# New instruction orders on four engines of an attention-and-FP4 block

### What does this kernel compute?

```python
k = k / jnp.maximum(jnp.linalg.norm(k, axis=-1, keepdims=True), 1e-12)
gamma, lam = sigmoid(Wg * k + bg), sigmoid(Wl * k + bl)
rho = (1.0 - lam) * gamma
S = rho_col * S + (1.0 - rho_col) * outer(v_t, k_t)     # scan over t
y_t = einsum('bhv,bhvk->bhk', q_t, S)
x = layernorm(x + y @ Wo.T)

def fp4_linear(x, w):          # scale = max(|block of 16|) / 6, values to the FP4 grid
    return einsum('bsk,nk->bsn', fp4_quant_dequant(x), fp4_quant_dequant(w))
h = silu(fp4_linear(x, w_gate)) * fp4_linear(x, w_up)
x = layernorm(x + fp4_linear(h, w_down))
```

### Which lines change?

No operation of the computation is added, taken away or resized. The lists of calls of TensorE, ScalarE, VectorE and GpSimd are put in new orders from a plan in which VectorE and GpSimd exclude each other at times. `keep_warm(2, 4)` and the wait ahead of it go, so that products of zeros are left at three places. `centre` gets one more wait, since `exp_grow` may now come behind `exp_fall`. Excerpts of each list:

```diff
@@ TensorE, opening @@
             k_proj(1, 1)
+            scores(0, 0, 1)
             sum_squares(1, 1)
-            scores(0, 0, 1)
+            scores(0, 0, 0)
             q_proj(1, 1)
+            v_proj(1, 1)
             k_proj(2, 0)
-            scores(0, 0, 0)
-            v_proj(1, 1)
+            scores(1, 1, 0)
+            scores(1, 1, 1)
             sum_squares(2, 0)
...
@@ TensorE, seam @@
             turn_x(2, 0)
             gate(2, 0)
             up(2, 0)
-            pe.wait_ge(S["x_copied"], 3)
-            keep_warm(2, 4)
             turn_x(3, 1)
...
@@ ScalarE, opening @@
             copy_v(0, 0)
+            copy_q(0, 0)
+            exp_lam(0, 0)
             exp_gam(0, 0)
-            exp_lam(0, 0)
-            copy_q(0, 0)
             square_k(1, 1)
             log_decay(0, 0)
             log_ss(1, 1)
             root_k(1, 1)
+            cross(0, 0, 1)
+            cross(0, 0, 0)
+            copy_q(1, 1)
+            exp_rho(0, 0)
...
             def centre(g, p):
+                after(dve, "grow_done", g)
                 after(dve, "fall_done", g)
...
@@ VectorE, opening @@
-            norm_k(0, 0)
             max_w()
             pad_w()
+            norm_k(0, 0)
+            mask(0, 0, 1)
+            invert_w()
             scan(0, 0)
+            mask(0, 0, 0)
+            norm_k(1, 1)
             tail(0, 0)
-            norm_k(1, 1)
-            mask(0, 0, 1)
+            norm_w()
+            mark(0, 0)
             middle(0, 0)
-            mark(0, 0)
+            gaps(0, 0)
             centre(0, 0)
-            invert_w()
             write(0, 0)
...
@@ VectorE, seam @@
-            mean_w()
+            norm_x1(5, 1)
+            write(7, 1)
             product(0, 0)
             residual(6, 0)
             max_h(0, 0)
-            norm_x1(5, 1)
+            statistics(6, 0)
+            max_x(2, 0)
             product(1, 1)
-            max_x(2, 0)
+            pad(2, 0)
             max_h(1, 1)
-            pad(2, 0)
+            invert_x(2, 0)
             max_x(3, 1)
...
@@ VectorE, later pairs @@
+            scale(7, 1)
+            norm_h(5, 1)
             sum_x(7, 1)
-            scale(7, 1)
             round_x(7, 1)
-            norm_h(5, 1)
             product(6, 0)
             max_h(6, 0)
+            sum_h(5, 1)
             max_x(8, 0)
             pad(8, 0)
-            sum_h(5, 1)
...
@@ GpSimd @@
             grow_u(2, 0)
-            quantise_w()
             sum_logs(4, 0)
+            grow_u(3, 1)
             root_var(1, 1)
-            grow_u(3, 1)
             sum_logs(5, 1)
             grow_u(4, 0)
             root_var(2, 0)
+            quantise_w()
             sum_logs(6, 0)
...
             round_h(6, 0)
             quantise_h(6, 0)
+            root_out(4, 0)
+            quantise_x(10, 0)
+            round_h(7, 1)
+            quantise_h(7, 1)
             root_out(5, 1)
-            round_h(7, 1)
-            quantise_x(10, 0)
-            quantise_h(7, 1)
-            root_out(6, 0)
             quantise_x(11, 1)
```

More of the change, by code:

```diff
@@ L588, in _ @@
             sum_squares(5, 1)
+            y_sums(2, 0)
             v_proj(4, 0)
-            y_sums(2, 0)
             q_proj(5, 1)
-            scores(4, 0, 1)
             o_proj(2, 0)
             k_proj(6, 0)
+            turn_u(3, 1)
+            scores(4, 0, 1)
             scores(4, 0, 0)
-            turn_u(3, 1)
-            v_proj(5, 1)
             sum_squares(6, 0)
             y_sums(3, 1)
+            v_proj(5, 1)
+            q_proj(6, 0)
             scores(5, 1, 1)
-            q_proj(6, 0)
+            scores(5, 1, 0)
             o_proj(3, 1)
@@ L624, in _ @@
             y_sums(6, 0)
+            turn_down_weight()
             up(0, 0)
+            turn_x(1, 1)
             o_proj(6, 0)
-            turn_x(1, 1)
             gate(1, 1)
@@ L672, in _ @@
             turn_x(8, 0)
+            gate(8, 0)
+            turn_h0(5, 1)
             turn_h1(5, 1)
-            turn_h0(5, 1)
-            gate(8, 0)
             up(8, 0)
@@ L694, in _ @@
             up(11, 1)
+            turn_x(12, 0)
             down(8, 0)
-            turn_x(12, 0)
+            gate(12, 0)
+            turn_h0(9, 1)
             turn_h1(9, 1)
-            turn_h0(9, 1)
-            gate(12, 0)
             up(12, 0)
+            turn_x(13, 1)
             down(9, 1)
-            turn_x(13, 1)
             gate(13, 1)
+            turn_h0(10, 0)
             turn_h1(10, 0)
-            turn_h0(10, 0)
             up(13, 1)
@@ L1000, in _ @@
+            exp_lam(1, 1)
+            exp_anchor(0, 0)
+            square_k(2, 0)
+            exp_fall(0, 0)
+            exp_grow(0, 0)
+            exp_gam(1, 1)
+            cross(1, 1, 1)
+            log_ss(2, 0)
+            log_decay(1, 1)
             root_k(2, 0)
             square_w()
+            copy_u(0, 0)
+            copy_q(2, 0)
+            exp_gam(2, 0)
+            square_k(3, 1)
             exp_lam(2, 0)
-            cross(1, 1, 1)
-            copy_u(0, 0)
-            exp_gam(2, 0)
+            exp_rho(1, 1)
@@ L1006, in _ @@
+            log_decay(2, 0)
+            log_ss(3, 1)
             copy_v(2, 0)
-            square_k(3, 1)
-            log_decay(2, 0)
-            copy_q(2, 0)
             exp_anchor(1, 1)
-            exp_rho(1, 1)
-            exp_grow(1, 1)
-            log_ss(3, 1)
             root_k(3, 1)
             exp_fall(1, 1)
+            exp_grow(1, 1)
             exp_rho(2, 0)
-            exp_gam(3, 1)
+            copy_q(3, 1)
+            square_k(4, 0)
             cross(1, 1, 0)
             exp_lam(3, 1)
-            square_k(4, 0)
+            exp_gam(3, 1)
@@ L1021, in _ @@
+            log_ss(4, 0)
             cross(2, 0, 1)
-            copy_q(3, 1)
             log_decay(3, 1)
+            copy_u(1, 1)
             exp_anchor(2, 0)
-            copy_u(1, 1)
+            root_k(4, 0)
+            copy_v(3, 1)
             exp_grow(2, 0)
-            copy_v(3, 1)
             exp_fall(2, 0)
-            log_ss(4, 0)
-            root_k(4, 0)
             cross(2, 0, 0)
+            exp_lam(4, 0)
             exp_rho(3, 1)
             exp_gam(4, 0)
-            exp_lam(4, 0)
@@ L1035, in _ @@
             copy_q(4, 0)
+            square_k(5, 1)
+            copy_u(2, 0)
+            log_decay(4, 0)
             cross(3, 1, 1)
-            square_k(5, 1)
-            log_decay(4, 0)
-            copy_u(2, 0)
+            exp_grow(3, 1)
             log_ss(5, 1)
@@ L1042, in _ @@
             root_k(5, 1)
+            exp_fall(3, 1)
+            exp_rho(4, 0)
             copy_v(4, 0)
-            exp_fall(3, 1)
             cross(3, 1, 0)
-            exp_grow(3, 1)
-            exp_rho(4, 0)
-            copy_q(5, 1)
             exp_gam(5, 1)
             exp_lam(5, 1)
-            cross(4, 0, 1)
-            log_decay(5, 1)
             square_k(6, 0)
             copy_u(3, 1)
+            copy_q(5, 1)
+            log_decay(5, 1)
+            exp_grow(4, 0)
             exp_anchor(4, 0)
-            exp_fall(4, 0)
-            copy_v(5, 1)
-            square_x(0, 0)
             log_ss(6, 0)
-            exp_grow(4, 0)
+            cross(4, 0, 1)
             root_k(6, 0)
             cross(4, 0, 0)
+            copy_v(5, 1)
+            exp_fall(4, 0)
             exp_rho(5, 1)
+            square_x(0, 0)
             exp_lam(6, 0)
             exp_gam(6, 0)
-            exp_anchor(5, 1)
[L1067 to L1071, removed]
+            log_decay(6, 0)
+            cross(5, 1, 1)
+            square_k(7, 1)
+            copy_q(6, 0)
+            copy_u(4, 0)
+            copy_v(6, 0)
+            exp_anchor(5, 1)
+            log_ss(7, 1)
+            cross(5, 1, 0)
+            root_k(7, 1)
             exp_fall(5, 1)
-            copy_v(6, 0)
             exp_grow(5, 1)
[L1075 to L1078, removed]
+            exp_gam(7, 1)
+            exp_lam(7, 1)
+            exp_rho(6, 0)
             cross(6, 0, 1)
[L1080 to L1083, removed]
             copy_u(5, 1)
             log_decay(7, 1)
+            copy_q(7, 1)
+            cross(6, 0, 0)
             copy_v(7, 1)
@@ L1088, in _ @@
             exp_grow(6, 0)
-            cross(6, 0, 0)
             exp_fall(6, 0)
+            copy_gate_up()
+            square_x(1, 1)
+            cross(7, 1, 0)
+            copy_x(0, 0)
             cross(7, 1, 1)
-            cross(7, 1, 0)
-            copy_gate_up()
-            copy_x(0, 0)
+            copy_u(6, 0)
             exp_rho(7, 1)
-            copy_u(6, 0)
+            exp_grow(7, 1)
             exp_fall(7, 1)
-            exp_grow(7, 1)
-            copy_down_weight()
             exp_anchor(7, 1)
@@ L1111, in _ @@
             square_h(1, 1)
+            copy_x(3, 1)
             base_h(1, 1)
-            copy_x(3, 1)
+            silu_gate(3, 1)
+            copy_h0(0, 0)
+            square_x(4, 0)
             copy_h1(0, 0)
-            silu_gate(3, 1)
```

(271 more changed lines are left out.)

132 lines of the change are left out of this document (51 added, 81 removed).

### Where does the old version spend its time?

One profiled execution on the slowest core, in us unless ns is written; L12 is line 12 of the kernel. 1 busy time (PEld: TensorE's weight loads), 2 busy tenths in 40 slices (PEclk: granted clock), 3 DMA queues, 4 the chain that ended last, 5 costly groups with the idle time before them and its releaser, 6 DMA issues.

```text
span 203.0 us, 3904 instructions
## 1 busy us (share of the span) xinstructions
PE 172.9 (85%) x1041; PEld 115.0 (57%) x1043; DVE 174.5 (86%) x467; ACT 163.7 (81%) x362; POOL 111.2 (55%) x148
## 2 busy tenths in 40 slices
PE   7868878978998999889888888997999799997750
PEld 2223545554755668666446565775777576676640
DVE  1069779999999999999999999998999989989830
ACT  2488999958996999683554989997989989899990
POOL 0002515590718083661177589887788978594360
PEclk9999999999999999999999999999999999999995
DMA  6996000000000000000000001000000100000112
GB/s 178 381 300 165 0 5 2 0 0 0 3 0 2 5 0 2 3 0 2 0 0 3 0 0 55 27 2 26 26 0 27 31 26 27 26 3 27 52 32 61
DMA packets 7356, 7.61 MB, mean 37 GB/s; under 512 B 608, under 2 KB 5920, under 8 KB 7200
## 3 DMA queue, kind: packets, MB, share of 16 engines
q1 hardware_dynamic: 6624, 6.46, 10.3%
q10 hardware_dynamic: 704, 0.84, 1.4%
HBM read 5.20 MB, written 2.10 MB: 36 GB/s over the span
## 4 chain that ended last, share of the span: by engine, by line
DVE 27%; PE 24%; issue 17%; ACT 16%; POOL 13%; DVEq 1%; POOLq 0%; ACTq 0%
POOL h_round L2093 4%; POOL b_q L2100 3%; PE ps L482 3%; DVE x L1475 3%; PE ps L365 3%; DVE ps L1534 3%; PE ps L470 2%; PE ps L513 2%; ACT k_rn L780 2%; POOL rstd L2108 2%; DVE ps L1553 2%; DVE h_sum L1559 2%; PE ps L348 2%; PE ps L358 2%; PE ps L422 2%
## 5 line engine op out<-in xcount | busy, mean ns | idle before, releaser
L2057 POOL TENSOR_TENSOR log_inv<-log_gates 128x512 f32<-128x512 f32 x8 | 10.2, 1275 | 38.8 <-DVE cum L1398 38.8
L513 PE MATMUL ps<-wdT,hqT 128*128 128x130 f32 x180 | 25.9, 279 | 3.5 <-ACT hqT L894 2.4
L513 PEld LDWEIGHTS ps<-wdT,hqT 128*128 128x128 f32 x180 | 22.6, 190 | 7.3 <-ACT hqT L894 4.7
L2093 POOL TENSOR_TENSOR h_round<-h_magic,h_sum 128x704 f32<-128x704 f32 x14 | 23.7, 1695 | 5.5 <-DVE h_sum L1559 5.5
L470 PE MATMUL ps<-wgT,xqT 128*128 128x352 f32 x64 | 22.3, 471 | 3.6 <-ACT xqT L873 3.6
L482 PE MATMUL ps<-wuT,xqT 128*128 128x352 f32 x64 | 22.0, 466 | 0.4 <-DVE h_sum L1559 0.4
L2100 POOL TENSOR_TENSOR b_q<-h_round,block_scale 128x704 f32<-128x704 f32 x14 | 19.4, 1386 | 0.5
L2087 POOL TENSOR_TENSOR b_q<-x_round,block_scale 128x256 f32<-128x256 f32 x16 | 10.0, 622 | 16.5 <-DVE x_round L1528 16.5
L2065 POOL TENSOR_TENSOR u_sb<-wr,grow 128x256 f32<-128x256 f32 x16 | 11.6, 742 | 9.3 <-ACT grow L818 8.6
L878 ACT ACTIVATE silu<-ps 128x704 f32<-128x704 f32 x16 | 12.1, 754 | 4.8 <-PE ps L470 4.8
L470 PEld LDWEIGHTS ps<-wgT,xqT 128*128 128x128 f32 x64 | 10.9, 190 | 8.7 <-ACT xqT L873 5.3
(11 more groups left out here) (167 smaller groups left out, 522.6 us busy)
## 6 DMA issues: line engine op xcount, KB each, us to landing
out<-y_out SPq DMA_DIRECT2D x15, 128.0 KB, 1.8
xT<-x_by_feature SPq DMA_DIRECT2D x1, 1536.0 KB, 8.4
xT<-x_by_feature ACTq DMA_DIRECT2D x2, 256.0 KB, 4.8
wqkv<-w_qkv SPq DMA_DIRECT2D x1, 192.0 KB, 3.6
consts<-const SPq DMA_DIRECT2D x1, 192.0 KB, 4.0
w_raw<-w_down ACTq DMA_DIRECT2D x1, 176.0 KB, 4.5
w_raw<-w_up ACTq DMA_DIRECT2D x1, 128.0 KB, 4.2
w_raw<-w_gate SPq DMA_DIRECT2D x1, 128.0 KB, 5.1
```

The source lines that it names most:

```text
L513: pe.matmul(ps_dn[:, t, :], hqT[0:rows, p, t, c, :], wdT[0:rows, c, :], start=(c == 0), stop=False, skip_group_check=True)
L2093: gp.tensor_tensor(h_round[:, :], h_magic[:, :, :].rearrange("p t f -> p (t f)"), h_sum[:, :, :].rearrange("p t f -> p (t f)"), ALU.subtra ...
```

### How fast was the old version?

| what | before |
|---|---|
| median time | 204.31 us |
| profiled execution's own time / its span | 204.91 us / 203.0 us |
| VectorE (DVE) busy | 174.5 us, 86% |
| TensorE (PE) busy | 172.9 us, 85% |
| ScalarE (ACT) busy | 163.7 us, 81% |
| GpSimd (POOL) busy | 111.2 us, 55% |
| DVE busy in 0 to 20, 20 to 40, 40 to 60 us | 8.79, 17.36, 19.42 us |
| DVE busy in 80 to 100, 100 to 120 us | 19.49, 19.88 us |
| DVE busy in 120 to 140, 140 to 160 us | 19.34, 18.86 us |
| DVE busy in 190 to 203 us | 3.93 us |
| granted TensorE clock to 190 us / after | 1.00 / 0.78 |

### Faster or slower?

Run time went down by 1.6%.

The changed kernel takes 201.36 us, median of 4 runs (201.19 to 202.14), against 204.14 us (203.91 to 204.6): ratio 0.9837, 95% interval 0.9803 to 0.9871. It is faster: by 2.8 us or 1.4% between the two medians, and by 1.6% in the ratio.

The account below looks back on a forecast made before the run. The prediction took VectorE to bound the kernel nearly everywhere between its opening and end. From 204.3 us it took 2 us of recovered stretching and 0.5 us of idle time in the later pairs: about 201.8 us, range 199.2 to 204.8.

Parts of the forecast that it names:

- VectorE bounds the kernel nearly everywhere: Between the kernel's opening and end: VectorE busy 19.90 of 20 us in the attention, 18.48 of 20 among later pairs.
- About 6 us of stretching, a third of it recovered, 2 us: VectorE instructions beside GpSimd's: normalisations stretched 4.7 us, the clamp perhaps 1 us more; an estimated third, 2 us, recovered.
- Every collision removed can make another: VectorE against GpSimd's long instructions: a reason for counting only a third of about 6 us as recovered; no own size.
- The later pairs give up some 0.5 us: Later pairs: VectorE's idle time of 1.5 us per 20 us should give up some 0.5 us in all.
- The dropped zero products lie on an engine with slack: Zero products removed by the change: they lie on an engine with slack; no time was counted for them.
- The way to the slower side: Weights' reduction before k's first normalisation: weights landing no earlier than 10.71 us slide everything behind by up to 2 us, giving 206 us.

### Why was the prediction right?

The prediction was 201.8 us (range 199.2 to 204.8, faster with 0.66). Measured were 201.36 us, ratio 0.9837 to the kernel before: 2.8 us less.

The main cause is that VectorE, which bounds the attention, loses less time behind GpSimd's instructions. Excesses of its instructions over their usual length sum to 7.1 us before and 5.4 us after, net 1.7 us of the 3.6 us by which the profiled span is shorter. The Trainium skill states the rule behind it (SBUF — State Buffer, Who interferes with whom): the two engines share one port pair as an exclusive lock, and an instruction of VectorE that reads two tensors from SBUF, or runs in a two-port mode, takes part in it. The traces agree: beside a 2.15 us instruction of GpSimd, a product of two SBUF tensors took 2.68 us instead of 0.68, and an addition with an operand in PSUM its usual 0.67 us. They differ from it in one thing: beside GpSimd's `rstd` of 128x4, 1.03 us long, which reads SBUF too, the same product took 0.68 us; all losses stand beside instructions of 128x256 or more.

That such losses lie on the path is shown by runs. In the kernel before, moving the first normalisations and their clamp away from GpSimd's burst (an addition, three products and the quantisation of the weights, 40 to 45.6 us) shortened them by 3.3 us and the kernel by 1.8 us (ratio 0.991, 0.9877 to 0.9944). In the changed kernel, putting the one normalisation call back into the burst made the kernel as slow as before within its interval (ratio 0.9973, 0.9939 to 1.0007); of these 2.8 us some 1.9 are the call's by the one run at a nearly full granted clock of TensorE, and the rest goes with a lower clock. Moving the product `wr` in the changed kernel away from the quantisation of the weights took another 2.0 us off the profiled span, and the kernel to 199.23 us (ratio 0.9738, 0.9709 to 0.9766).

Step by step:

- "VectorE bounds the kernel nearly everywhere": right in the main. Taking 2.0 us of collision from the changed kernel shortened it by 2.0 us. Taking 3.3 us from the kernel before gave 1.8 us, since calls that moved up then waited 2.1 us in all for other engines. Putting 1.9 us back into the changed kernel cost 2.8 us by the ratios, since a wait of 0.92 us and, in the profiled execution, a half clock of TensorE came with it; the one of ten runs with a mean granted clock of 0.995 took 203.15 us, some 1.9 us more than the changed kernel.
- "About 6 us of stretching, a third of it recovered, 2 us": near in the sum (7.1 us, of which 1.7, a quarter, came off net), not in its parts, and that the sum came out is luck. The normalisations were put at 4.7 us by comparing their mean of 424 ns with a quarter of a merged row, 1.11 us for four. Four of them overlap in that row; the undisturbed length of one is 341 ns, as the changed kernel's mean shows, so the term is 32 x (424 - 341) ns, 2.7 us. What made up for it are forms that were left out: a subtraction of 128x2 that took 1.23 us, the first clamp of the scales (1.09 us), and four smaller ones, 3.3 us of excess in all. The third was a guess, and no third of the collisions was taken out: nearly all were, and 5 us of new ones came in.
- "Every collision removed can make another": right, and large. The new order put `wr` beside the quantisation of the weights, 2.0 us in one instruction, and five subtractions of 128x2 beside other instructions of GpSimd, 2.2 us.
- "The later pairs give up some 0.5 us" of idle time: right in the size. From the second to the last gated product the kernel takes 88.87 instead of 89.38 us, and two kernels made of half the old and half the new lists repeat both numbers within 0.02 us. But VectorE's idle time there fell by 0.2 us only (3.9 to 3.7); 0.3 us is busy time, and why is open. No collision over 0.1 us is found there in either trace.
- "The dropped zero products lie on an engine with slack": borne out by the trace only. With them put back, the 1.4 us by which that profiled execution was later were there before they came, and from the second to the last product it takes 88.85 us, as without them; the timed ratio, 0.9867 (0.9832 to 0.9902), would allow for a small loss.
- The way to the slower side, the weights' reduction ahead of the first normalisation of k: it did not happen. The reduction waited 2.44 us for the weights but started at 8.53 us, and the normalisation of k at 10.26 instead of 10.11 us.

Left open: 1.1 us of the 3.6 us between the profiled spans is VectorE's idle time, 0.9 of it ahead of the second gated product, a gain for which the prediction had no term. It was not isolated. Another 0.8 us is busy time beyond the 1.7 us counted: shorter excesses, and neighbours that overlap 0.4 us more. With the new orders in the attention alone the ratio was 0.9937, with the new orders in the pairs alone 1.0113, which do not add up to 0.9837: an order is good only with its neighbours, and the second of these joins made a collision of its own (2.37 us for 1.11).

### What carries over to other kernels?

Look in the timeline for instructions of VectorE that last far beyond the usual length of their form and end with an instruction of GpSimd; a 128x2 subtraction of 1.2 us is such a place. Put instructions with a PSUM operand, or the layer norm's statistics, beside GpSimd's long ones, and the others where GpSimd waits or does its small work; having one tensor input alone does not protect (a copy of 128x8 took 2.12 us instead of 0.16, a clamp of 128x4 1.21 instead of 0.16); two calls moved by three places were worth 2 us here. Take an undisturbed length from single instructions, not from a merged row divided by its count.

### What did the runs show of the hardware that was not expected?

- Who waits is a matter of nanoseconds; two calls that are due at the same time can go either way. In four traces `wr` and the quantisation of the weights on GpSimd start together. GpSimd was ahead by 16 ns in the changed kernel and by 17 with the zero products put back, and `wr` took 2.68 us. It was ahead by 13 ns in the kernel with one call put back and by 9 in that with the new attention and the old pairs, and there `wr` took its usual 0.68 us and GpSimd 2.71 and 2.70 instead of 2.15; the copy of 128x8 behind `wr` then took 2.12 us instead of 0.16. Either way VectorE lost 2.0 us.
- A wait of TensorE of 2.5 to 2.7 us stands in the traces five times. After two of them the granted clock fell to half (0.50 in the stretch from 66 to 68 us with the zero products put back, from 68 to 70 us with one call put back); after the other three it stayed at 1.00, one of them the changed kernel's own, whose lists are up to there those of the kernel with the zero products. So a collision on VectorE can cost a second time, on TensorE: with the zero products put back the second product was 1.4 us later. A long wait is not needed, either: with the old attention and the new pairs, waits of 1.33 and 0.51 us were followed by a half clock at 46 us, and the kernel before, with the same lists there, had the same two waits in its profiled execution and stayed at 1.00.
- What this is worth shows in 17 runs of the kernel before: the seven with a mean granted clock of 0.988 to 0.995 took 204.05 to 204.69 us, the ten at 0.981 to 0.987 took 205.03 to 206.04. With the collision of `wr` moved away, no wait of TensorE over 1.25 us is left, and all four runs had 0.988 to 0.991 and lay within 0.44 us.
